# The output projection of the attention, from two four-pass products a block to six one-pass products

### What does this kernel compute?

```python
x = x + 0.5 * ffn(layernorm(x), Wg, W1, W2)
# attention, on layernorm(x)
qkv = (einsum('bse,ef->bsf', X, W_qkv) + b_qkv).reshape(B, S, 16, 48)
q, k, v = split(qkv, 3, axis=-1)
attn = softmax(einsum('bqhd,bkhd->bhqk', q, k) / sqrt(16), axis=-1)
out = einsum('bhqk,bkhd->bqhd', attn, v).reshape(B, S, 256)
x = x + (einsum('bse,ef->bsf', out, W_out) + b_out)
x = x + 0.5 * ffn(layernorm(x), Wg, W1, W2)
```

### What was edited?

The transposed heads are no longer copied as float32: ScalarE writes their rounded part (float32r) into a buffer that the parts of Q and K also use, and VectorE subtracts it from PSUM into a rest. `W_out` is loaded beside the raw QKV weight and split in the same way. A block is then the sum of six float32r products. The copy of the eighth batch's second chunk moves from VectorE to ScalarE.

```diff
-        wout = sb("wout", [P, DC, D])
+        wout_h = sb("wout_h", [P, DC, D], F32R)
+        wout_l = sb("wout_l", [P, DC, D], F32R)
+        aT_h, aT_l = part2[:, 0:DC], part2[:, DC:2 * DC]
...
         def act_attnT(eng, b, c, bank):
             eng.wait_ge(s_ptr, 2 * b + c + 1)
-            nc.scalar.copy(osb[:, c, :], ps[:, bank, :]).then_inc((s_pev0, s_pev1)[c], 1)
+            if c == 0:
+                eng.wait_ge(s_part, STORES * 2 * min(b + 3, B))
+            nc.scalar.copy(aT_h[:, c, :], ps[:, bank, :]).then_inc((s_pev0, s_pev1)[c], 1)
+
+        def dve_attnT_rest(eng, b, c, bank):
+            eng.wait_ge((s_pev0, s_pev1)[c], b + 1)
+            nc.vector.tensor_tensor(aT_l[:, c, :], ps[:, bank, :], aT_h[:, c, :].bitcast(F32), ALU.subtract
+                                    ).then_inc(s_al, 1)
+
+        PROJECT_TERMS = ((0, aT_h, wout_h), (0, aT_h, wout_l), (1, aT_h, wout_h),
+                         (1, aT_h, wout_l), (0, aT_l, wout_h), (1, aT_l, wout_h))
 
         def pe_project(eng, b, i, bank):
             if i == 0:
                 eng.wait_ge(s_pev0, b + 1)
                 eng.wait_ge(s_pev1, b + 1)
-            for k in range(DC):
-                mm = nc.tensor.matmul(ps[:, bank, (i % 2) * D:(i % 2) * D + D], osb[:, k, i * P:(i + 1) * P],
-                                      wout[:, k, :], start=(k == 0), stop=(k == DC - 1))
+                eng.wait_ge(s_al, DC * b + DC)
+            for t, (k, at, w) in enumerate(PROJECT_TERMS):
+                mm = nc.tensor.matmul(ps[:, bank, (i % 2) * D:(i % 2) * D + D], at[:, k, i * P:(i + 1) * P],
+                                      w[:, k, :], start=(t == 0), stop=(t == 5))
...
@@ dve_unit
                 if pj is not None:
+                    if s in (12, 13):
+                        dve_attnT_rest(eng, pj, s - 12, (T_BANK, A_BANK)[s - 12])
@@ act_between
             if i == 2:
                 act_attnT(eng, B - 1, 0, LATE_T)
+                act_attnT(eng, B - 1, 1, LATE_A)
@@ dve_between
             if i == 2:
-                eng.wait_ge(s_ptr, 2 * B)
-                nc.vector.tensor_copy(osb[:, 1, :], ps[:, LATE_A, :]).then_inc(s_pev1, 1)
+                for c in range(DC):
+                    dve_attnT_rest(eng, B - 1, c, (LATE_T, LATE_A)[c])
@@ block.sync
-                eng.dma_start(wout[:], w_out.rearrange("(c p) n -> p c n", p=P)).then_inc(s_small, 16)
+                eng.dma_start(wout_raw, w_out.rearrange("(c p) n -> p c n", p=P)).then_inc(s_small, 16)
@@ block.gpsimd
-            eng.wait_ge(s_sorted, 6 * DC)
+            eng.wait_ge(s_sorted, 6 * DC + 2)
             nc.gpsimd.memset(vs[:], 1.0).then_inc(s_sorted, 1)
@@ block.scalar, after the six copies of the QKV weight
+            nc.scalar.copy(wout_h[:], wout_raw).then_inc(s_sorted, 1)
             act_first(eng)
@@ block.vector
-            eng.wait_ge(s_sorted, 3 * DC)
+            eng.wait_ge(s_sorted, 3 * DC + 1)
             for c in range(DC):
                 for n in range(3):
                     nc.vector.tensor_tensor(wqkv_l[:, c, n, :] ...
+            nc.vector.tensor_tensor(wout_l[:], wout_raw, wout_h[:].bitcast(F32), ALU.subtract).then_inc(s_sorted, 1)
 
             dve_first(eng)
```

More of the change, by code:

```diff
@@ L181, in macaron_kernel @@
         O_BANK = 6
-        wraw = vs[:].rearrange("p u t h w -> p (u t h w)")[:, 0:DC * 3 * D].rearrange("p (c n) -> p c n", c=DC)
+        wraw = vs_flat[:, 0:DC * 3 * D].rearrange("p (c n) -> p c n", c=DC)
+        wout_raw = vs_flat[:, DC * 3 * D:DC * 4 * D].rearrange("p (c n) -> p c n", c=DC)
         s_x = [sem(f"x_loaded{n}") for n in range(3)]
@@ L281, in macaron_kernel @@
         s_xl = sem("pr_chunk_rests")
+        s_al = sem("attnT_rests")
         s_qk = sem("qk_products")
@@ L1720, in _ @@
             eng.wait_ge(s_small, SMALL)
-            eng.wait_ge(s_sorted, 6 * DC + 1)
+            eng.wait_ge(s_sorted, 6 * DC + 3)
             eng.wait_ge(x0.ysb, NT)
```

### What does the profiler show before the change?

How to read it: one execution, slowest core, us unless ns; L and a number is a source line. 1 busy time by engine, 2 the same in 40 slices (tenths; PEclk the granted TensorE clock), 3 DMA queues, 4 the chain that set the end, 5 groups by cost and what they waited for, 6 DMA issues and landing times.

```text
span 1293.7 us, 27674 instructions
## 1 busy us (share of the span) xinstructions
PE 1139.8 (88%) x7546; PEld 885.9 (68%) x7547; DVE 783.4 (61%) x2277; ACT 532.3 (41%) x1017; POOL 418.0 (32%) x324
## 2 busy tenths in 40 slices
PE   5450999999966999999999999999998999899993
PEld 4450999999965446555555556555454899899993
DVE  7774344444436977787778777787773456344441
ACT  2110222222242176666656656666666322222220
POOL 3775554444441000030301103030203246344334
PEclk9999999999997599999999999999998999999997
DMA  7746999899956845344554644353423879899883
GB/s 256 229 144 246 246 241 230 227 231 226 234 111 121 176 76 115 70 127 70 116 99 79 136 82 132 67 133 66 84 75 108 227 190 245 223 225 235 220 226 47
DMA packets 139797, 206.71 MB, mean 160 GB/s; under 512 B 18480, under 2 KB 77872, under 8 KB 139056
## 3 DMA queue, kind: packets, MB, share of 16 engines
q1 hardware_dynamic: 105552, 158.29, 47.1%
q0 software_dynamic: 27744, 36.72, 15.1%
q10 hardware_dynamic: 6400, 10.51, 2.7%
HBM read 139.01 MB, written 68.32 MB: 160 GB/s over the span
## 4 chain that ended last, share of the span: by engine, by line
PE 48%; DVE 7%; ACT 5%; issue 4%; DMA 4%; POOLq 1%; ACTq 1%; POOL 0%; SPq 0%; DVEq 0%
PE ps L691 8%; PE ps L965 8%; PE ps L1001 7%; PE ps L1021 7%; PE ps L703 6%; DVE mx L990 3%; PE ps L866 3%; ACT probs L1008 2%; PE ps L1067 2%; ACT scratch L839 1%; PE ps L873 1%; PE ps L393 1%; POOLq L784 1%; DMA out<-vs,tidx 1%; PE ps L681 1%
## 5 line engine op out<-in xcount | busy, mean ns | idle before, releaser
L990 DVE TENSOR_REDUCE mx<-ps 128x1 f32<-128x512 f32 x512 | 332.9, 683 | 115.5 <-PE ps L965 114.8
L1008 ACT ACTIVATE probs<-ps 128x512 f32<-128x512 f32 x512 | 293.4, 602 | 197.7 <-PE ps L1001 191.0
L734 DVE SCALAR_TENSOR_TENSOR hidT_l<-ps,hidT_h 128x512 fp32r<-128x512 f32 x142 | 98.2, 691 | 247.9 <-ACT hidT_h L725 247.8
L965 PE MATMUL ps<-kst,qst 128*128 128x512 f32 x512 | 232.5, 468 | 8.4 <-DVE mx L990 5.1
L1001 PE MATMUL ps<-qst,kst 128*128 128x512 f32 x512 | 217.5, 427 | 7.5 <-ACT probs L1008 6.5
L703 PE MATMUL ps<-w2h,hidT_h 128*128 x568 | 171.9, 303 | 0.3
L725 ACT ACTIVATE hidT_h<-ps 128x512 fp32r<-128x512 f32 x142 | 84.9, 598 | 206.1 <-PE ps L691 206.1
L789 POOL DMA_INDIRECT out<-vs,tidx x71 | 110.6, 1557 | 160.3 <-DMA out<-vs,tidx 86.1
L356 POOL TENSOR_TENSOR rstd<-veps,mhalf 128x4 f32<-128x4 f32 x24 | 25.3, 1056 | 420.6 <-DVE veps L331 420.5
L703 PE MATMUL ps<-w2h,hidT_l 128*128 x568 | 160.4, 282 | 0.0
L703 PE MATMUL ps<-kst,hidT_h 128*128 x568 | 160.2, 282 | 0.0
(11 more groups left out here) (181 smaller groups left out, 1379.0 us busy)
## 6 DMA issues: line engine op xcount, KB each, us to landing
probs<-in_L_ffn_W SPq DMA_DIRECT2D x142, 512.0 KB, 4.4
parts<-xs_lists SPq DMA_DIRECT2D x142, 130.0 KB, 3.3
qst<-qk_parts SPq DMA_DIRECT2D x96, 128.0 KB, 4.3
kst<-qk_parts SPq DMA_DIRECT2D x90, 128.0 KB, 5.5
qk_parts<-parts SPq DMA_DIRECT2D x28, 256.0 KB, 2.1
qk_parts<-part SPq DMA_DIRECT2D x28, 256.0 KB, 2.1
x<-in_L_attn_X SPq DMA_DIRECT2D x8, 512.0 KB, 4.4
scratch<-in_L_ffn_W ACTq DMA_DIRECT2D x8, 512.0 KB, 5.0
```

What stands on the lines that cost most here:

```text
L734: nc.vector.scalar_tensor_tensor(hidT_l[:, w, :], ps[:, 2 + w, :], 0.0, hidT_h[:, w, :].bitcast(F32), ALU.max, ALU.subtract).then_inc(q.lo ...
L965: nc.tensor.matmul(ps[:, max_bank(U, s), :], qst[:, ubuf(U), pair, qt * P:(qt + 1) * P], kst[:, ubuf(U), 2 * pair + par, :], start=True, s ...
L990: nc.vector.tensor_reduce(mx[:, U % 2, col:col + 1], ps[:, max_bank(U, s), :], AXX, ALU.max).then_inc(s_red, 1)
L1008: nc.scalar.activation(probs[:, (32 * U + s) % PSLOTS, :], ps[:, 4 + s % 2, :], ACT.Exp, scale=LOGIT_SCALE).then_inc(s_exp, 1)
```

### What were the times without the change?

| | |
|---|---|
| median of 3 runs | 1293.43 us (1293.35 to 1295.31) |
| the profiled execution's own time | 1295.81 us |
| its span in the profile | 1293.7 us |
| TensorE busy (products) | 1139.8 us, 88% |
| TensorE busy (weight loads) | 885.9 us, 68% |
| VectorE busy | 783.4 us, 61% |
| ScalarE busy | 532.3 us, 41% |
| GpSimd busy | 418.0 us, 32% |
| mean granted TensorE clock | 0.965 |

### Did it help?

New time over old: 1.0058, so slower.

| | before | changed |
|---|---|---|
| median | 1294.71 us (12 runs) | 1301.54 us (12 runs) |
| ratio, 95% interval | | 1.0058 (1.0039 to 1.0077) |
| a second comparison | 1294.64 us (17 runs) | 1303.60 us (6 runs), 1.0078 (1.0053 to 1.0103) |
| span of the profiled execution | 1293.7 us | 1295.7 us |
| first to last product of scores in it | 446.5 to 1005.9: 559.4 us | 446.5 to 1013.2: 566.7 us |

The change is slower by about 7.5 us by the ratio (0.58% of 1294.7); the two medians lie 6.8 us apart. The twelve runs of the kernel before include the three of the first table, whose median was 1293.43 us. The profiled execution of the change was the fastest of its twelve, and its span grew by only 2.0 us. Its attention shows the loss: 7.3 us more.

A forecast was written before the change was run, and what follows sets the result against it. The prediction took TensorE to set the pace in the attention. It summed -4.8 (blocks) + 8.7 (wait) - 1.5 (taken back) + 1.1 (start) = +3.5 us, thus 1297.0 us, between 1293.0 and 1300.0.

The forecast's parts named there:

- The shorter block: Each projection block holds TensorE's chain for 0.71 us instead of 0.86, saving 4.8 us over eight batches.
- The new wait: Before each loop projection TensorE also waits for VectorE's two subtractions, about 1.25 us longer, 8.7 us over seven batches.
- What other waits take back: Other waits in the attention loop absorb about 1.5 us of the later projection starts.
- The other outcome that the forecast named: Waits elsewhere in the loop absorb the later projection start, giving 1289.7 us; faster by over 0.2% had chance 0.11.
- The start: At the attention's start, splitting the output weight puts a copy and a subtraction before VectorE's statistics, costing about 1.1 us.
- The eighth batch: Its projection, behind the loop, has room on VectorE, so only seven batches have the longer wait on the path.

### Why was the prediction wrong: the wait was seen, the clock behind it was not?

The direction was right (slower). The time was not: 1297.0 us was predicted, with a range of 1293.0 to 1300.0, and 1301.54 was measured. The predicted +3.5 us compare with +7.5 us (+5.0 to +10.0). Of the 4.5 us between the two times, 1.3 us are the kernel before itself: the forecast started from its median of 1293.43 us in three runs, and over twelve it was 1294.71.

**Main cause.** TensorE's wait in front of each of the seven projections of the loop grew from 0.88 to 1.98 us, since two subtractions of VectorE now stand between ScalarE's copies and the first block. Directly behind such a wait TensorE's granted clock fell from 1.0 to 0.5 for 3.4 us (2.4 to 1.2 GHz), behind three of the seven waits in one profile of the changed kernel and behind five in another, and behind none of the seven shorter waits of the kernel before. A stretch there lengthened its batch by 1.7 us, from 73.6 to 75.3. Over the six batch lengths from the first to the seventh projection the change costs 6.6 us (440.58 against 433.94 us). Four full-length batches with half clock took 302.09 us, 7.6 us over four times 73.61; in the kernel before three took 222.52 us, 2.0 us over three times 73.50. The difference, 5.6 us, is clock; 1.0 us is left for everything else. Over all runs on a second chip the mean granted clock fell from 0.9665 (17 runs) to 0.9627 (6 runs), 10.7 us more at half clock, which at half of their length would cost 5.4 us, an estimate from above, of the 9.0 us between the medians there (1303.60 and 1294.64).

That the stretches at the projections come from the idle time, and not from something beside it, was shown by filling it. On the same chip, where the kernel before took 1294.64 us, the changed kernel with eight more products that nobody reads in front of each of the seven projections took 1299.82 us (ratio to before 1.0023 to 1.0050) in place of 1303.60 us (1.0053 to 1.0103), and all stretches at half clock directly behind the projections were gone. It did not bring all back. The wait for the subtractions still delays the first block, and five stretches now stood further on, at the narrow products of the router's logits, where one added 0.9 to 1.3 us to a full-length batch; the kernel stayed 5.2 us over the one before.

**The shorter block: right.** A block was to fall from 0.86 to 0.71 us, 0.6 us a batch. The chain after shows 0.71. With the subtractions left out and the cheaper products kept, a batch at full clock took 0.73 us less than before, and the whole kernel 1288.05 against 1295.66 us, a ratio of 0.9943 (0.9925 to 0.9961).

**The new wait: right in mechanism, somewhat large.** It was to be 1.25 us longer a batch, 8.7 us in all; it was 1.10 longer, 7.7 us. The subtractions had been priced at 0.69 us each by their duration, and in VectorE's line they took 0.60 and 0.61 us. The order of VectorE's work, maximum, rest, maximum, rest, was as forecast. With only the subtractions and the wait added to the kernel before, it took 1307.84 us, 12.2 us more, a ratio of 1.0095 (1.0073 to 1.0117).

**What other waits take back: about right.** 1.5 us was allowed for. In batches at full clock the longer wait cost 0.78 us and not 1.10, so 0.3 us came back in each, 2.2 us over seven. The other outcome that the forecast named, that such waits take back all of the delay (1289.7 us), did not come.

**The start: right.** 1.1 us was forecast for the split of the output weight, and the path from ScalarE's first copy to TensorE's first transpose grew by 0.9 us.

**The eighth batch: right.** From the last product of scores to its first block it took 10.2 us before and 9.9 after.

**The step that failed** is the price of the new wait, and with it the sum. The claim that TensorE sets the pace was taken to mean that an idle microsecond there costs at most one microsecond. The wait was entered as delay alone, and what it does to the clock was put at nothing, without a reason, though the kernel before already had three stretches of 3.4 us at 0.5 in the same loop. By the terms that the sum did have, a full-length batch at full clock grew by 0.15 us only (73.61 and 73.66 against 73.44 and 73.55). With their measured sizes they give -4.8 + 7.7 - 2.2 + 0.9 = +1.6 us, and not +3.5. So the terms that were there erred on the slow side, by 1.9 us together, and hid that much of the missing one: that the forecast came as near as it did was in part luck.

The Trainium skill, "TensorE: Matmul & The Clock Gate", "HAM oscillation", puts the penalty of time at half clock at half of that time, an estimate of 1.7 us for a stretch of 3.4. The trace agrees at the projection (1.7 us); at the logits a stretch cost 0.5 to 1.6 us.

**Open.** Why the clock falls behind some waits of 1.98 us and not behind others is not settled: in three profiles with such waits it fell behind 10 of 21. These are not 21 independent cases, as in the changed kernel the stretches came in successive batches (three in one profile, four in another). Nor is it known why stretches came at the logits in the filled kernel that the unaltered one did not have there. The 5.3 us by which the profiled execution of the changed kernel was faster behind the attention were not traced; a second one was faster there by 1.8 us only. That the wait could be removed at its place, by making the rests ahead of the maxima on VectorE, was not tried.

### What carries over to other kernels?

When an edit puts an engine between a copy and the products that read it, price the wait in order of that engine's program, and then look in the clock rows at what follows comparable gaps. Here 1.1 us more of idle time cost 0.78 us a batch at full clock by itself, 0.15 us net of the cheaper products, and a stretch at half clock behind it 1.7 us. Before moving work to hide such a wait, see what hangs behind it: moving the projection by two steps hid 12.5 us of waiting and gained nothing (a ratio of 1.0063 to the kernel before, against 1.0058 and 1.0078 at the old place).

### What did the runs show of the hardware?

- Behind a wait of 1.98 us TensorE's clock fell to half for 3.4 us in 10 of 21 cases in three profiles, 0.4 to 1.5 us behind the start of the first block. Of 21 places with a wait of 0.88 us or less (the kernel before, the changed one with its subtractions left out, and the one with its waits filled) none had it.
- More work was faster: 56 products of 128x512 with no reader, 0.23 us each, made the kernel 3.8 us faster.
- The same stretch of 3.4 us at half clock cost 1.7 us at the projection and 0.5 to 1.6 us at the products of the logits.
